# Two gated-memory phases: new orders in the tile loop, gates in two halves, the context kept for the second layer

## The chip, the cores and the metric

The program runs on one core of one Trainium2 chip. The metric is the device time of one execution in microseconds, the median of several. The core has five engines that run their own instruction lists and meet only at semaphores: PE (matrix products), DVE and POOL (elementwise work), ACT (table functions, copies), SP (issues DMAs).

## The reference

A decoder of two layers over x and a context ctx, both 128 sequences of 64 tokens of 128 numbers, in float32. Each layer adds to x in turn an attention-like block, a gated memory that reads the context, and an expert block. The change touches the gated memory alone, which both layers have (keys and values are the context itself, 4 heads of 32):

```
q = layernorm(x); k = v = ctx
ig, fg = concat(q, k, v) @ ig_kernel + ig_bias, ... @ fg_kernel + fg_bias      # 4 numbers a token each
cs = cumsum(log_sigmoid(fg)) over the tokens
log_D[s, t] = cs[s] - cs[t] + ig[t]  for t <= s, else -inf;  m = max over t
C = (q_h k_h^T / sqrt(32)) * exp(log_D - m)
h = C / (max(|sum_t C|, exp(-m)) + 1e-6) @ v_h
x = x + layernorm over the 32 of h * outnorm_weight
```

## The kernel before, in words

`phase_mlstm` runs once for each layer: for layer 0 with `scan_out`, the turned output of the scan before it, which is added to x first; for layer 1 without. The 8192 tokens are 16 groups `g` of 512 tokens (G = 16, T = 4 blocks of 128 partitions). SP's instructions, and so all DMAs here, go out in program order on one queue.

The load stage goes over the groups. SP loads x (4 buffers, `x_in`) and the context (3 buffers, `c_in`) of a group; the expert weights of the layer (4.6 MB) are put on the queue after the third group. PE turns the scan output (layer 0 only, L656) and the context (L662) by transposes; ACT copies the turned context to `ct` (L770). DVE takes statistics (`norm_stats`) and normalises the group before (`normalise`, L97); POOL takes the reciprocal root (`ln_rstd`, L91) and then centres the context head by head into `cv` (L840 to L848: a tree of sums, a scaling, a subtraction; a column of ones closes each head). PE turns the normalised x (`turn_q`), ACT copies it to `qt` (`keep_q`).

Gates are worked out for a quarter of the groups at a time, `q` = 0 to 3, inside the load stage: `gate_products` on PE (L679, L683: both gates into the banks `p_in` and `p_forget`, then one semaphore), `add_bias` on DVE (L896), `log_gates` on ACT, `maxima` on DVE (L902 to L910, scans along the tokens), `turn_back` on PE (L693), `split_maxima` (L915 to L921) and `keep_u` (L927) on DVE, `floors` on ACT. The last quarter comes after the last group.

The tile loop goes over 64 tiles, n = 4g + h, a tile being one head of one group. PE: `exponents` (L706, 8 small products into `bank_a`, two buffers), for even n `products` (L720, two heads at once), and two tiles later `weigh` (L739, into the sum banks, which are again `p_in` and `p_forget`). ACT: `decays` (L800, exponentials of a tile), and once a group `squares` (L808). DVE: `weights` (L935) for each tile; once a group `divide` (L949 to L960), which reads the four heads' sums and so frees the sum banks for the next group's first `weigh`, `sum_squares` (L965) and `add_residual` (L970, L974). POOL: once a group a multiplication by the weight (L857) and a root (L859, L861), between `sum_squares` and `add_residual`. SP stores the sum and loads a later group's x again (`load_residual`).

The order on each engine is written out by hand as loops with conditions on n; PE's and DVE's are

```
for n in range(TILES + 2):                        # PE
    if n < TILES: exponents(n); products(n) if n % 2 == 0
    if n >= 2:    weigh(n - 2)
for n in range(1, TILES + 13):                    # DVE
    weights(n); n % 4 == 1: divide((n - 5) // 4)
    n % 4 == 0: sum_squares((n - 8) // 4);  n % 4 == 3: add_residual((n - 11) // 4)
```

Of the kernel before, what the change touches and what calls it, by code (L numbers as in the profile page):

```python
# [16 lines left out]
P = 128  # L17
A, S, D = 128, 64, 128
TOK = A * S
T = 4  # L20
# [503 lines left out]
def phase_mlstm(nc, w, tag, x, ctx, out, const, eps, ahead, scan_out=None):  # L524
# [6 lines left out]
    with Phase(nc, tag) as ph:  # L531
# [9 lines left out]
        c_in = ph.sb("c_in", [P, NC, T, D])  # L541
# [31 lines left out]
        x_loaded = [ph.sem(f"x_loaded{k}") for k in range(NX)]  # L573
        c_loaded = [ph.sem(f"c_loaded{k}") for k in range(NC)]
# [4 lines left out]
                    "msum_done", "parts_done", "turned_back", "u_ready", "floor_done", "d_ready", "exp_done", "q_ready", "c_done", "pv_done", "h_read", "squared",  # L579
# [5 lines left out]
        def toks(g, t):  # L585

            return slice((g * T + t) * P, (g * T + t + 1) * P)

# [9 lines left out]
        def _(sp):  # L598
# [46 lines left out]
            sp.wait_ge(s["ahead_loaded"], 16 * len(ahead))  # L645
            for k in range(NX):
                sp.wait_ge(stored[k], 16 * (G // NX))

        @block.tensor
        def _(pe):  # L650
            def turn_inputs(g):
                if scan_out is not None:
                    if g >= 2:
                        pe.wait_ge(s["x_used"], g - 1)
                    for t in range(T):
                        last = pe.transpose(bank_a[:, g % 2, t * P:(t + 1) * P], scan_out[:, toks(g, t)], const["ident"])  # L656
                    last.then_inc(s["y_turned"], 1)
                pe.wait_ge(c_loaded[g % NC], 16 * (g // NC + 1))
# [14 lines left out]
            def gate_products(q):  # L673
                pe.wait_ge(s["q_kept"], 4 * q + 4)
                pe.wait_ge(s["c_kept"], 4 * q + 4)
                if q:
                    pe.wait_ge(s["floor_done"], q)

                pe.matmul(p_in[:, :], later_row[:, :], later[:, :], start=True, stop=False, skip_group_check=True)  # L679
                for k, rows_of in ((0, qt), (1, ct)):  # L680
                    for gate, o in ((0, p_in), (1, p_forget)):
                        for j in range(4):
                            last = pe.matmul(o[j * DH:(j + 1) * DH, :], gate_w[:, k, gate, :],  # L683
                                             rows_of[:, (q * 4 + j) * GT:(q * 4 + j + 1) * GT],
                                             start=(k == 0 and gate == 1), stop=(k == 1), skip_group_check=True)
                last.then_inc(s["gates_in"], 1)
# [9 lines left out]
            def exponents(n):  # L696
# [11 lines left out]
                last.then_inc(s["d_ready"], 1)  # L708

            def products(n):  # L710
# [4 lines left out]
                for t in range(T):  # L715
                    for k in (h, h + 1):
# [5 lines left out]
                        if t == T - 1:  # L722
                            last.then_inc(s["q_ready"], 1)

            def weigh(n):
# [3 lines left out]
                if h == 0:  # L729
                    pe.wait_ge(s["c_copied"], g + 1)  # L730
# [10 lines left out]
                last.then_inc(s["pv_done"], 1)  # L741

            pe.wait_ge(s["w_ready"], 1)
            for k in range(G + 3):
# [10 lines left out]
            pe.wait_ge(s["c_kept"], G)  # L755
            for n in range(TILES + 2):
                if n < TILES:
                    exponents(n)
                    if n % 2 == 0:
                        products(n)  # L760
                if n == 1:
                    turn_back(NQ - 1)
                if n >= 2:
                    weigh(n - 2)

        @block.scalar
        def _(act):
# [23 lines left out]
            def decays(n):  # L791
# [3 lines left out]
                act.wait_ge(s["d_ready"], n + 1)  # L795
# [14 lines left out]
            for k in range(G + 4):  # L810
                if k < G:
# [8 lines left out]
            for n in range(TILES + 10):  # L820
# [4 lines left out]
                if n % T == 3 and n >= 7 and (n - 7) // T < G:  # L825
                    squares((n - 7) // T)

        @block.gpsimd
        def _(pool):
            pool.memset(cv[:, :, :, :, :].rearrange("p g t h d -> p (g t h) d")[:, :, DH:DH + 1], 1.0)  # L830
# [3 lines left out]
            for g in range(G):  # L834
                pool.wait_ge(s["stats_done"], g + 1)
                ln_rstd(pool, spread[:, g % 2], const["minus_half"], rstd[:, g % 2]).then_inc(s["rstd_done"], 1)
# [5 lines left out]
                while half > 1:  # L842
                    half //= 2
                    pool.tensor_tensor(c_sum[:, g % 2, :, 0:half], c_sum[:, g % 2, :, 0:half], c_sum[:, g % 2, :, half:2 * half], ALU.add)
# [5 lines left out]
                                   ALU.subtract).then_inc(s["c_copied"], 1)  # L850
            pool.wait_ge(s["w_ready"], 1)
# [13 lines left out]
        def _(dve):  # L865
# [33 lines left out]
            def maxima(q):  # L899
# [5 lines left out]
                dve.drain()  # L905
                dve.scalar_tensor_tensor(u[:, :], p_in[:, :], gate_b[:, 0:1], cs[:, :], ALU.add, ALU.subtract)
# [23 lines left out]
            def weights(n):  # L930
                dve.wait_ge(s["q_ready"], n + 1)
                dve.wait_ge(s["exp_done"], n + 1)
                if n >= 3:
                    dve.wait_ge(s["pv_done"], n - 2)
# [6 lines left out]
            def divide(g):  # L941
                half = TH // 2
                dve.wait_ge(s["pv_done"], T * g + T)
# [1279 lines left out]
def build(nc, w, x, ctx, out):  # L2223
# [3 lines left out]
    xs1 = nc.dram_tensor("xs1", (ROWS, 2 * D + 2), F32, kind="Internal").ap()  # L2227
    with Phase(nc, "all") as keep:
# [19 lines left out]
        with Phase(nc, "R0") as found:  # L2248
            route = route_tiles(found, True)
            with Phase(nc, "W0") as weights:  # L2250
                wt, ahead = expert_tiles(weights, layer0)
                with Phase(nc, "L0") as l0:
# [11 lines left out]
                    phase_mlstm(nc, mlstm_weights(w, "l0"), "m0", x, ctx, x2, const, 1e-6, ahead, xn_t)  # L2264
# [3 lines left out]
        with Phase(nc, "W1") as weights:  # L2268
            route = route_tiles(weights, False)
            wt, ahead = expert_tiles(weights, layer1)  # L2270
            phase_mlstm(nc, mlstm_weights(w, "l1"), "m1", x4, ctx, x5, const, 1e-5, ahead)
# [119 lines left out]
```

## Time and profile before

| | us |
|---|---|
| median of 3 runs | 4527.4 (4527.2 to 4528.22) |
| the profiled execution | 4517.64 |
| its span, first to last instruction | 4515.8 |
| busy: PE, DVE | 3691.8 (82%), 3397.2 (75%) |
| busy: ACT, POOL | 2644.2 (59%), 1461.6 (32%) |
| mean granted clock of PE | 0.823 of 2.4 GHz |

The profile is one execution taken by the hardware profiler. Its page gives busy times and the chain of work that ended last; a timeline lists instructions of one engine, line, operation, and tiles (output<-input), merged where they follow each other (xcount), with the idle time before and what ended it in brackets. A float32 product shows as two matrix instructions. Times count from the start of the span.

### The profile page before, as it was taken

The page shows a single profiled execution, that of the slowest core. Times are in us where ns is not written, and L with a number is a line of the kernel's source. Part 1 is how long each engine was busy: PE and PEld are TensorE (multiplying, and loading weights), DVE is VectorE, ACT ScalarE, POOL GpSimd, SP SyncE. Part 2 cuts the span into 40 slices and gives each one's busy share as a digit, 9 for nine tenths or more (in the row PEclk, how much of TensorE's full clock was granted, in tenths as well). Part 3 has the DMA queues.
Part 4 walks back from the last instruction along what each step waited for, and adds up shares of the span by engine and source line. Part 5 has one row for each costly group of instructions (what it writes and reads, how often), then busy time and mean ns, then how long its engine had stood idle before and what let it go on. Part 6 is the DMA issues. An engine that isn't in the chain of part 4 may idle for free. (4 is left out here: it accounts for less than half of the span.)

```text
span 4515.8 us, 72982 instructions
## 1 busy us (share of the span) xinstructions
PE 3691.8 (82%) x22824; PEld 2264.7 (50%) x22825; DVE 3397.2 (75%) x5197; ACT 2644.2 (59%) x4967; POOL 1461.6 (32%) x1188
## 2 busy tenths in 40 slices
PE   2598989668686976999999999999999996683279
PEld 1133333347455973555555555555555553473268
DVE  5799999766443435898999999999999996666723
ACT  2676766434224755777777777777777773341045
POOL 1177776645472003110111112210111101552533
PEclk9799999865677996888898989888888887655589
DMA  1000000321122220000000000000000002211222
GB/s 46 0 1 0 0 0 0 103 66 52 57 68 60 67 78 14 6 10 7 10 10 11 8 8 10 11 8 8 10 10 11 6 3 77 59 52 40 89 85 68
DMA packets 171897, 138.76 MB, mean 31 GB/s; under 512 B 21066, under 2 KB 154971, under 8 KB 171108
## 3 DMA queue, kind: packets, MB, share of 16 engines
q1 hardware_dynamic: 157764, 104.92, 7.8%
q0 software_dynamic: 13824, 29.98, 2.1%
q8 instruction: 162, 2.65, 0.2%
q14 instruction: 147, 1.20, 0.1%
HBM read 84.15 MB, written 51.20 MB: 30 GB/s over the span
## 5 line engine op out<-in xcount | busy, mean ns | idle before, releaser
L2191 DVE COPY_PREDICATED at_tab<-at_bit,at_tab 128x1040 f32<-128x1040 int16 (+5 forms) x384 | 837.8, 2182 | 37.5 <-issue 0.5
L478 POOL TENSOR_TENSOR sc_drive<-sc_num,sc_wx 128x1024 f32<-128x1024 f32 x128 | 457.9, 3578 | 179.3 <-DVE sc_wx L497 112.5
L1860 PE MATMUL at_pa<-at_qz,at_kf 32*128 32x512 f32 x512 | 304.4, 946 | 9.7 <-ACT at_th L2012 3.4
L502 DVE TENSOR_TENSOR_SCAN sc_h<-sc_decay,sc_drive 128x1024 f32<-128x1024 f32 x128 | 291.9, 2280 | 5.7 <-POOL sc_drive L478 5.7
L2074 ACT ACTIVATE at_pr<-at_at,at_mx 128x128 f32<-128x128 f32 x1024 | 271.8, 416 | 33.9 <-DVEq L2181 27.0
L1800 POOL TENSOR_TENSOR at_xb<-at_x_in,at_bo 128x512 f32<-128x512 f32 x16 | 50.3, 3144 | 735.4 <-DVEq L2175 735.3
L1786 POOL DMA_INDIRECT at_yt<-ys,at_from_row x136 | 266.6, 1960 | 60.6 <-issue 60.6
L2027 ACT ACTIVATE at_vint<-at_pa,at_cols 128x512 int32<-128x512 f32 x256 | 176.1, 688 | 181.1 <-PE at_pa L1869 180.6
L1869 PEld LDWEIGHTS at_pa<-at_tri,at_th 128*128 128x128 f32 x2048 | 248.0, 195 | 48.2 <-issue 29.7
L91 POOL TENSOR_TENSOR at_rstd<-at_spread,all_small 128x4 f32<-128x4 f32 x16 | 16.7, 1046 | 783.2 <-DVEq L2129 783.2
L1542 ACT ACTIVATE f_hid<-f_pf,f_ws 128x128 f32<-128x128 f32 x840 | 240.7, 369 | 46.1 <-PE f_pf L1495 45.7
L1898 PE MATMUL at_at<-at_over,all_ident 128*128 128x512 f32 x512 | 263.2, 596 | 3.1 <-DVEq L2209 2.9
L1900 PE MATMUL at_at<-at_step,all_ident 128*128 128x512 f32 x512 | 262.3, 594 | 0.0
L1869 PE MATMUL at_pa<-at_tri,at_th 128*128 128x128 f32 x2048 | 254.1, 281 | 10.0 <-ACTq L2021 9.7
L394 PE MATMUL sc_kin<-sk_delta,sc_near 128*128 (+1 forms) x512 | 250.2, 612 | 7.2 <-ACTq L439 5.7
L2157 DVE TENSOR_SCALAR at_bit<-at_sh 128x1040 int16<-128x1040 int16 (+5 forms) x384 | 248.2, 646 | 8.7 <-issue 1.9
L380 PE MATMUL sc_py<-sc_hc,all_ident 128*128 128x512 f32 x512 | 246.4, 603 | 7.5 <-ACT L_xn_t L452 6.7
L1891 PE MATMUL at_at<-at_tab,all_ident 128*128 128x512 f32 x512 | 238.7, 609 | 0.0
L1879 PE MATMUL at_pa<-at_pos,at_qf 32*128 32x512 f32 x512 | 231.5, 681 | 7.4 <-ACT at_tab L2035 4.1
L2012 ACT ACTIVATE at_th<-at_pa 128x512 f32<-128x512 f32 x256 | 150.9, 597 | 141.5 <-PE at_pa L1860 137.8
L1495 PE MATMUL f_pf<-f_xt,f_ws 128*128 128x128 f32 x1680 | 228.8, 280 | 0.0
L1506 PE MATMUL f_py<-W_wt,f_hid 128*128 x1664 | 228.5, 281 | 0.0
(342 smaller groups left out, 8277.4 us busy)
## 6 DMA issues: line engine op xcount, KB each, us to landing
x<-m_x_in SPq DMA_DIRECT2D x48, 256.0 KB, 2.4
m_x_in<-x SPq DMA_DIRECT2D x48, 256.0 KB, 3.3
f_xr<-xs SPq DMA_DIRECT2D x76, 129.0 KB, 2.0
f_xr<-xs SPq DMA_DIRECT2D x140, 64.0 KB, 1.7
ys<-f_yo SPq DMA_DIRECT2D x136, 64.0 KB, 1.6
m_c_in<-in_ctx SPq DMA_DIRECT2D x32, 256.0 KB, 3.1
r_x_in<-x SPq DMA_DIRECT2D x32, 256.0 KB, 2.6
W_wt<-in_l0f_cat SPq DMA_DIRECT2D x1, 4624.0 KB, 16.7
```

What stands on the lines that cost most here:

```text
L380: last = pe.matmul(py[:, cols], const["ident"], hc[:, n % 2, cols], start=(n == 0), stop=(n == N - 1))
L394: last = pe.matmul(kin[:, cols], near[:, n, :], delta[:, bass.ds(c * CH + q * HALF, HALF)], start=False, stop=True, skip_group_check=True)
L478: pool.tensor_tensor(drive[:, s], num[:, s], wx[:, s], ALU.mult).then_inc(drive_done, 1)
L502: dve.tensor_tensor_scan(h[:, :], decay[:, n % 2], drive[:, n % 2], 0.0, ALU.mult, ALU.add)
L1786: pool.indirect_dma_start(out=yt[:, gs, c, :], out_offset=None, in_=ys[:, :], in_offset=bass.IndirectOffsetOnAxis(ap=from_row[:, gs, c:c + ...
L1860: pe.matmul(pa[:, n % 2].rearrange("p (h q) -> p h q", h=HG), kf[own, c[2], tok_of(c)], qz[own, c[2], :, tok_of(c)], start=True, stop=True ...
L1869: last = pe.matmul(pa[:, n % 2, h * P:(h + 1) * P], th[:, n * HG + h, :], tri[:, :], start=True, stop=True)
L1898: pe.matmul(at[:, n * HG:(n + 1) * HG, :], const["ident"], over[:, n * HG:(n + 1) * HG, :], start=False, stop=False, skip_group_check=True)
L1900: last = pe.matmul(at[:, n * HG:(n + 1) * HG, :], const["ident"], step[:, n * HG:(n + 1) * HG, 0:P], start=False, stop=True, skip_group_ch ...
L2074: exps = act.activation(pr[:, c, h, :], at[:, h, :], ACT.Exp, bias=mx[:, c, h:h + 1])
L2157: dve.tensor_scalar(bit[:, k % 2, :, 0:n], sh[:, c, :, 0:n], 2 << k, None, ALU.bitwise_and)
L2191: dve.copy_predicated(tab[:, c, :, 0:n], bit[:, k % 2, :, 0:n], tab[:, c, :, 1 << k:W])
```

## The change

It has four parts. (1) Layer 0 stores the turned context `ct` and the centred context `cv` of each group to memory, after its load stage; layer 1 loads them and neither turns nor centres. (2) `gate_products` handles one gate at a time: the forget gate first, the input gate one step later, each with a semaphore of its own. (3) In the tile loop PE's order is by pairs of tiles, with `exponents` of a second head ahead of `weigh`; on DVE `divide` comes before the tile's `weights`, and `sum_squares`, `add_residual`, and ACT's `squares` come at earlier tiles. (4) `d_ready`, `q_ready` and `pv_done` count each row half of the last product, so waits on them ask for twice the number.

```diff
+        first = scan_out is not None
+        c_in = ph.sb("c_in", [P, NC, T, D]) if first else None
 # SP: load(g)
                 sp.dma_start(x_in[:, g % NX], src[g]).then_inc(x_loaded[g % NX], 16)
+                if not first:
+                    sp.dma_start(ct[:, g * GT:(g + 1) * GT], context[0][g]).then_inc(ct_loaded[g // 4], 16)
+                    return
...
+            def keep_context(g):
+                sp.wait_ge(s["c_kept"], g + 1)
+                sp.wait_ge(s["c_copied"], g + 1)
+                sp.dma_start(context[0][g], ct[:, g * GT:(g + 1) * GT]).then_inc(s["c_stored"], 16)
+                sp.dma_start(context[1][g], flat_v(g)).then_inc(s["c_stored"], 16)
...
+            if not first:
+                for g in range(G):
+                    sp.dma_start(flat_v(g), context[1][g]).then_inc(cv_loaded[g // 4], 16)
             for g in range(NX):
                 load_residual(g)
             for g in range(G):
+                if first:
+                    keep_context(g)
                 sp.wait_ge(s["summed"], g + 1)
...
 # PE
-            def gate_products(q):
...
+            def gate_products(q, gate):
+                o = (p_in, p_forget)[gate]
+                if gate == 1:
+                    pe.wait_ge(s["q_kept"], 4 * q + 4)
+                    pe.wait_ge(s["c_kept"], 4 * q + 4) if first else pe.wait_ge(ct_loaded[q], 16 * 4)
+                    if q:
+                        pe.wait_ge(s["forget_done"], q)
+                else:
+                    if q:
+                        pe.wait_ge(s["floor_done"], q)
+                    pe.matmul(o[:, :], later_row[:, :], later[:, :], start=True, stop=False, skip_group_check=True)
...
+                last.then_inc(s["gates_in"] if gate == 1 else s["inputs_in"], 1)
...
                     if k == 4 * q + 6:
-                        gate_products(q)
+                        gate_products(q, 1)
+                    if k == min(4 * q + 7, G + 2):
+                        gate_products(q, 0)
...
-            for n in range(TILES + 2):
+            for n in range(0, TILES + 2, 2):
                 if n < TILES:
                     exponents(n)
-                    if n % 2 == 0:
-                        products(n)
-                if n == 1:
+                    products(n)
+                if n % NH == 2:
+                    exponents(n + 1)
+                if n == 0:
+                    exponents(n + 1)
                     turn_back(NQ - 1)
                 if n >= 2:
                     weigh(n - 2)
+                    if n % NH == 0 and n < TILES:
+                        exponents(n + 1)
+                    weigh(n - 1)
...
 # ACT
-                if n % T == 3 and n >= 7 and (n - 7) // T < G:
-                    squares((n - 7) // T)
+                if n % T == 2 and n >= 6 and (n - 6) // T < G:
+                    squares((n - 6) // T)
 # POOL
+                if first:
+                    centre_context(g)
 # DVE, maxima(q)
+                dve.wait_ge(s["inputs_in"], q + 1)
                 dve.scalar_tensor_tensor(u[:, :], p_in[:, :], gate_b[:, 0:1], cs[:, :], ALU.add, ALU.subtract)
...
             for n in range(1, TILES + 13):
+                if n % T == 1 and 5 <= n and (n - 5) // T < G:
+                    divide((n - 5) // T)
                 if n < TILES:
                     weights(n)
-                if n % T == 1 and n >= 5 and (n - 5) // T < G:
-                    divide((n - 5) // T)
-                if n % T == 0 and n >= 8 and (n - 8) // T < G:
-                    sum_squares((n - 8) // T)
-                if n % T == 3 and n >= 11 and (n - 11) // T < G:
-                    add_residual((n - 11) // T)
+                if n % T == 1 and 9 <= n and (n - 9) // T < G:
+                    add_residual((n - 9) // T)
+                if n % T == 3 and 7 <= n and (n - 7) // T < G:
+                    sum_squares((n - 7) // T)
...
```

## Rows read from the trace of the kernel before

**Rows 1.** Table by stretches: stretch, length, busy time of each engine, clock, DMA share, GB/s.
```profile
3837.00:3910.00 73.00, 44.48 (x239) 27.28 (x239) 59.35 (x195) 26.92 (x43) 60.75 (x99) 0.66 0.32 92
...
3949.00:4077.00 128.00, 106.44 (x2240) 95.36 (x2240) 82.80 (x210) 58.12 (x238) 65.38 (x42) 0.50 0.19 54
```

**Rows 2.** Timeline, DVE: first and last `divide` of layer 0, then layer 1.
```profile
1010.42 0.15 DVE L949 SCALAR_TENSOR_TENSOR m_den<-m_p_in,m_floor 128x8 f32<-128x8 f32 x1
...
1147.55 0.17 DVE L949 SCALAR_TENSOR_TENSOR m_den<-m_p_in,m_floor 128x8 f32<-128x8 f32 x1 [0.19 <-issue]
...
3947.48 0.15 DVE L949 SCALAR_TENSOR_TENSOR m_den<-m_p_in,m_floor 128x8 f32<-128x8 f32 x1
...
4083.67 0.17 DVE L949 SCALAR_TENSOR_TENSOR m_den<-m_p_in,m_floor 128x8 f32<-128x8 f32 x1 [0.19 <-issue]
```

**Rows 3.** Timeline, PE in layer 1's loop: start, length, instructions, idle before.
```profile
4071.02 1.13 PE L720 MATMUL m_pb<-m_qt,m_ct 32*64 32x64 f32 x32
...
4072.08 0.64 PE L739 MATMUL m_p_in<-m_cv,m_cm 64*64 64x33 f32 x8
...
4073.07 0.43 PE L706 MATMUL m_pa<-m_mt_b,m_minus_pick 128*64 128x64 bf16 x8
...
4073.43 0.64 PE L739 MATMUL m_p_in<-m_cv,m_cm 64*64 64x33 f32 x8
...
4074.43 0.43 PE L706 MATMUL m_pa<-m_mt_b,m_minus_pick 128*64 128x64 bf16 x8
...
4077.46 0.64 PE L739 MATMUL m_p_in<-m_cv,m_cm 64*64 64x33 f32 x8 [1.54 <-DVEq L961]
```

**Rows 4.** Timeline of the same period, DVE and POOL.
```profile
4071.18 0.68 DVE L970 TENSOR_TENSOR m_hb<-m_hb,m_hrstd 128x512 f32<-128x512 f32 x1
...
4071.94 1.60 DVE L974 TENSOR_TENSOR m_x_in<-m_x_in,m_hb 128x512 f32<-128x512 f32 x1
...
4073.75 0.42 DVE L935 SCALAR_TENSOR_TENSOR m_cm<-m_pb,m_dm 128x256 f32<-128x256 f32 x1 [0.22 <-issue]
...
4074.09 0.67 DVE L965 TENSOR_REDUCE m_msq<-m_sq 128x16 f32<-128x512 f32 x1
...
4074.99 0.42 DVE L935 SCALAR_TENSOR_TENSOR m_cm<-m_pb,m_dm 128x256 f32<-128x256 f32 x1 [0.22 <-issue]
...
4075.24 2.91 POOL L861 TENSOR_TENSOR m_hrstd<-m_hrstd,m_half_h 128x16 f32<-128x16 f32 x1
...
4075.33 0.15 DVE L949 SCALAR_TENSOR_TENSOR m_den<-m_p_in,m_floor 128x8 f32<-128x8 f32 x1
```

**Rows 5.** Timeline, DVE in layer 1's load stage.
```profile
3836.63 0.87 DVE L81 BATCH_NORM_STATS2 m_stats<-m_x_in 128x6 f32<-128x128 f32 x4 [7.50 <-DMA m_x_in<-x]
...
3839.64 0.88 DVE L81 BATCH_NORM_STATS2 m_stats<-m_x_in 128x6 f32<-128x128 f32 x4
...
3908.64 1.65 DVE L97 TENSOR_SCALAR m_qn<-m_x_in,m_mean_var,m_rstd 128x128 f32<-128x128 f32 x4 [2.29 <-POOL m_rstd L91]
```

**Rows 6.** Timeline: DVE and PE at layer 0's gates, then DVE at layer 1's.
```profile
968.27 0.75 DVE L896 TENSOR_SCALAR m_forget<-m_p_forget,m_gate_b 128x512 f32<-128x512 f32 x1
...
972.42 0.69 DVE L902 SCALAR_TENSOR_TENSOR m_soft<-m_forget,m_soft 128x512 f32<-128x512 f32 x1 [2.03 <-ACT m_soft L783]
...
979.26 0.75 DVE L921 SCALAR_TENSOR_TENSOR m_mt_b<-m_mt_part,m_part_of,m_mt_rest 128x512 bf16<-128x512 bf16 x1
...
982.20 1.94 PE L683 MATMUL m_p_in<-L_xn_t,m_gate_w 128*32 128x512 f32 x8
...
983.90 1.93 PE L683 MATMUL m_p_forget<-L_xn_t,m_gate_w 128*32 128x512 f32 x8
...
988.77 0.75 DVE L896 TENSOR_SCALAR m_forget<-m_p_forget,m_gate_b 128x512 f32<-128x512 f32 x1 [7.52 <-PE m_p_forget L683]
...
3925.83 0.75 DVE L896 TENSOR_SCALAR m_forget<-m_p_forget,m_gate_b 128x512 f32<-128x512 f32 x1 [5.95 <-PE m_p_forget L683]
```

**Rows 7.** Waits of DVE in layer 0's load stage: total us, times, longest.
```profile
DVE m_x_in L882 <- PE m_pa L656: 9.0, 3, 3.9
```

More of the change, by code:

```diff
@@ L521, in _, with phase_mlstm @@
             chunks(dve, chunk)
-def phase_mlstm(nc, w, tag, x, ctx, out, const, eps, ahead, scan_out=None):
+def phase_mlstm(nc, w, tag, x, ctx, out, const, eps, ahead, context, scan_out=None):
     SCALE = float(DH) ** -0.5
@@ L573, in phase_mlstm @@
         x_loaded = [ph.sem(f"x_loaded{k}") for k in range(NX)]
+        ct_loaded, cv_loaded = [[ph.sem(f"{n}_loaded{q}") for q in range(NQ)] for n in ("ct", "cv")]
         c_loaded = [ph.sem(f"c_loaded{k}") for k in range(NC)]
@@ L587, in toks, with flat_v @@
             return slice((g * T + t) * P, (g * T + t + 1) * P)
+        def flat_v(g):
+            return cv[:, g].rearrange("p t h d -> p (t h d)")
         def product_bank(h):
@@ L657, in turn_inputs @@
                     last.then_inc(s["y_turned"], 1)
+                if not first:
+                    return
                 pe.wait_ge(c_loaded[g % NC], 16 * (g // NC + 1))
@@ L671, in turn_q @@
                 last.then_inc(s["q_turned"], 1)
-            def gate_products(q):
[L674 to L679, printed above, removed]
-                for k, rows_of in ((0, qt), (1, ct)):
[L681 to L686, printed above, removed]
+            def gate_products(q, gate):
[9 more added lines that the diff above has]
+                    pe.matmul(o[:, :], later_row[:, :], later[:, :], start=True, stop=False, skip_group_check=True)
+                for k, rows_of in ((0, qt), (1, ct)):
+                    for j in range(4):
+                        last = pe.matmul(o[j * DH:(j + 1) * DH, :], gate_w[:, k, gate, :],
+                                         rows_of[:, (q * 4 + j) * GT:(q * 4 + j + 1) * GT],
+                                         start=(k == 0 and gate == 1), stop=(k == 1), skip_group_check=True)
+                last.then_inc(s["gates_in"] if gate == 1 else s["inputs_in"], 1)
             def turn_back(q):
@@ L729, in weigh @@
                 if h == 0:
-                    pe.wait_ge(s["c_copied"], g + 1)
+                    pe.wait_ge(s["c_copied"], g + 1) if first else pe.wait_ge(cv_loaded[g // 4], 16 * 4)
                     if g:
@@ L810, in _ @@
             for k in range(G + 4):
-                if k < G:
+                if k < G and first:
                     keep_c(k)
@@ L833, in _, with centre_context @@
             pool.drain()
-            for g in range(G):
-                pool.wait_ge(s["stats_done"], g + 1)
-                ln_rstd(pool, spread[:, g % 2], const["minus_half"], rstd[:, g % 2]).then_inc(s["rstd_done"], 1)
+            def centre_context(g):
                 pool.wait_ge(c_loaded[g % NC], 16 * (g // NC + 1))
@@ L843, in _ @@
                     half //= 2
-                    pool.tensor_tensor(c_sum[:, g % 2, :, 0:half], c_sum[:, g % 2, :, 0:half], c_sum[:, g % 2, :, half:2 * half], ALU.add)
+                    pool.tensor_tensor(c_sum[:, g % 2, :, 0:half], c_sum[:, g % 2, :, 0:half],
+                                       c_sum[:, g % 2, :, half:2 * half], ALU.add)
                     pool.drain()
@@ L850, in _ @@
                                    ALU.subtract).then_inc(s["c_copied"], 1)
+            for g in range(G):
+                pool.wait_ge(s["stats_done"], g + 1)
+                ln_rstd(pool, spread[:, g % 2], const["minus_half"], rstd[:, g % 2]).then_inc(s["rstd_done"], 1)
+                if first:
+                    centre_context(g)
             pool.wait_ge(s["w_ready"], 1)
@@ L2227, in build @@
     xs1 = nc.dram_tensor("xs1", (ROWS, 2 * D + 2), F32, kind="Internal").ap()
+    context = [nc.dram_tensor(n, shape, F32, kind="Internal").ap()
+               for n, shape in (("ctx_t", (G, D, GT)), ("ctx_v", (G, P, T * NH * (DH + 1))))]
     with Phase(nc, "all") as keep:
@@ L2263, in build @@
                         phase_scan(nc, w, xn_t, const, delta, split, guard)
-                    phase_mlstm(nc, mlstm_weights(w, "l0"), "m0", x, ctx, x2, const, 1e-6, ahead, xn_t)
+                    phase_mlstm(nc, mlstm_weights(w, "l0"), "m0", x, ctx, x2, const, 1e-6, ahead, context, xn_t)
                 phase_route(nc, layer0, "r0", x2, xs0, const, True, wt, route)
@@ L2270, in build @@
             wt, ahead = expert_tiles(weights, layer1)
-            phase_mlstm(nc, mlstm_weights(w, "l1"), "m1", x4, ctx, x5, const, 1e-5, ahead)
+            phase_mlstm(nc, mlstm_weights(w, "l1"), "m1", x4, ctx, x5, const, 1e-5, ahead, context)
             phase_route(nc, layer1, "r1", x5, xs1, const, False, wt, route)
```

28 lines of the change are left out of this document (16 added, 12 removed).

## The prediction, made before the result was known

> **What bounds the kernel now.** I read the page first. By it no engine is the bound of the whole program, and its chain of waits lies in the last expert stage, which the change doesn't touch; so I went on by stretches. The two gated-memory phases lie at about 859 to 1160 and 3812 to 4098 us; nothing else is edited. Each has three stretches with limits of their own, and the table by stretches gives them [rows 1].
>
> The loop over 64 tiles (16 groups of 4 heads). In 128 us of layer 1's loop PE is busy 106 us, DVE 83, ACT 58, POOL 65, and PE's granted clock is 0.50, the 1.2 GHz level, all the way. Busy 83% is nearly a bound; the rest is one stall a group. The starts of the first and the last `divide` of each loop are 137.13 and 136.19 us apart over 15 periods: 9.14 and 9.08 us [rows 2]. PE's rows of one period [rows 3] show its content: two heads' `products` 1.06 (4071.02 to 4072.08), `weigh` 0.99, `exponents` 0.36 (4073.07 to 4073.43), the next `weigh` 1.00 (to 4074.43). After the group's last `weigh` PE has one `exponents` and one `products`, 1.42 us, and then stands 1.54 us: it waits for `divide`, which has to empty the two sum banks. `divide` starts only at 4075.33, 0.90 after that `weigh` ended, because DVE runs `sum_squares` (4074.09) and `weights` (4074.99) first [rows 4]; from its start to PE's next `weigh` it is 2.13 us.
>
> Layer 1's load stage. DVE waits 7.50 us for the fourth x group, which lies behind the expert weights' load, starts at 3836.63 and ends its last `normalise` at 3908.64 + 1.65 = 3910.29 [rows 5]. That last one had waited 2.29 us for POOL's reciprocal root, which sits in POOL's order behind the centring of the context. POOL is busy 61 of 73 us there, DVE 59 [rows 1].
>
> The gates between them. After the last load DVE stands 7.52 us (layer 0) and 5.95 us (layer 1) for `gate_products`, which computes both gates before it tells anybody [rows 6]. In layer 0's load stage DVE waited three times for PE, 9.0 us in all and 3.9 at most, for the turned scan output that PE brings only after the same products [rows 7].
>
> **The change part by part.**
>
> The loop. PE's new order has `exponents` of the heads 4g and 4g+2 in front, and those of 4g+3 move into the gap before the `weigh` that waits for `divide`. `divide` moves in front of that tile's `weights`, `sum_squares` in front by one tile, `add_residual` by two. From the `weigh` that `divide` releases (4077.46 in the old rows) PE now has: `weigh` 1.00 twice, `exponents` 0.36, `products` 1.06, `weigh` 0.99, `exponents` 0.36, `weigh` 1.00 = 5.77. Then `divide` starts: nothing is ahead of it on DVE, so I add 0.2 for the semaphore (estimate, from DVE's 0.19 to 0.22 idle before released work [rows 2, 4]), and 2.13 to the next `weigh`: 8.10 us. In that gap PE has 0.36 + 1.06 + 0.36 = 1.78 of work for 2.33 us, so 0.55 of stall stays.
> The edit has its own wait: what is queued behind `divide` on DVE is `weights`, `add_residual`, `weights`, and PE's third `weigh` waits for the last. I let `weights` start with PE's `weigh`, at 4077.46; by [rows 4] it is 0.34 from a `weights` to the next work (4074.99 to 4075.33), 0.76 between the passes of `add_residual`, 1.81 from the second to the next `weights` (4071.18, 4071.94, 4073.75), and 0.42 for that: 4080.79. PE comes to that `weigh` at 4077.46 + 3.42 = 4080.88. The two paths tie; I take 8.15. ACT (58 of 128 us) is no path. Gain over 15 periods: 137.13 - 122.25 = 14.9 and 136.19 - 122.25 = 13.9, together 28.8. Bounds: 7.6, if the whole remaining stall went, and 8.8, if `sum_squares`' 0.67 came onto the path too: gains of 45 and 9. Tail and start of the loops I leave as they are.
>
> Context from memory in layer 1. It takes away 128 PE transposes, 32 ACT copies and POOL's centring; x and turned context come in with one DMA each, the centred one in 16 DMAs after the x loads. What is late next is DVE. One round of statistics and `normalise` that POOL did not delay took 3836.63 to 3839.64, 3.01 us [rows 5]. From 3836.63: 13.4 rounds to the last `normalise` 40.4; three `add_bias` of 0.95 (0.75 by its row and the drain with its 0.2) 2.9; two times maxima and their split, 972.42 to 980.01 or 7.6 each, 15.2 [rows 6]; two short copies and log waits 1.3 (the log arrives 4.15 after `add_bias` starts, DVE has 3.96 of work till then; the copies move an eighth of the columns of a 0.75 us pass: estimate). 59.8, so 3896.4 instead of 3910.3: 13.9 earlier. Then a new wait: the third maxima started at once before, as the log had come during POOL's delay; now it waits as in layer 0, 2.03 us [rows 6]. 11.9 remain. Bounds: 6 (DVE keeps half of its disturbed passes) and 15 (the log wait goes too).
> Its loads: 512 KB per 3.0 us is 171 GB/s; the stage moved 92 GB/s at a DMA share of 0.32, so 288 would be a full share [rows 1]. The centred context (4.1 MB) is issued behind the last x load and ahead of the residual loads; at that rate it takes 14 us, and its first use is some 25 us off. Cover gone, it would cost what it is late, up to 15. POOL's memset that goes lay beside DMA waits: 0.
> The stores in layer 0: 32 DMAs, 8.3 MB, behind the load stage on SP's queue, between residual loads and stores of x. The loop's DMA share is 0.19 at 54 GB/s; 64 GB/s more bring it to about 0.42. A residual load is issued three groups, over 24 us, ahead of its use, and the last pair of stores before the last group's sum. I take 0; bounds 0 and +5 (one pair of stores at the full-share rate, 1.9 us, in front of the last x store, and the same again of issue).
>
> Gates in two parts. The forget half needs two of four blocks, 1.70 each at the lower clock level (982.20 to 983.90), and no longer waits for `floors`. DVE's wait after the last quarter's turn-back becomes 2 x 1.70 - 0.1 = 3.3: 4.2 less in layer 0, 2.6 less in layer 1 [rows 6]. The input half runs under ACT's log and DVE's scan, which take longer. Bounds 0 and 10 together (clock up or the input half late).
> In layer 0's load stage the scan output's turn stands behind one half instead of both, 3.4 instead of 6.8 us, which covers nearly all of the three waits [rows 7]; but the input half now stands in front of the next group's turn and makes a new one there. I take half of the 9.0, 4.5 less; bounds 0 and 9.
>
> Counting a tile's `weigh`, `products` and `exponents` in both row halves adds semaphore increments on matmuls that are there anyway: 0.
>
> Sum: 28.8 + 11.9 + 4.2 + 2.6 + 4.5 = 52.0. The profiled execution took 4517.64 us (span 4515.8 and 1.8 around it), 9.8 less than the median shown, 4527.4; it would come to 4466. I carry the difference to the median: 4527.4 - 52.0 = 4475.
>
> A weighing of the clock: rows 1 show the loop's PE at 1.2 GHz while it was busy 83% of 128 us. The Trainium skill, TensorE: Matmul & The Clock Gate, What's actually happening, says that the clock is halved by default and that an engine kept busy is let up to 2.4 GHz. By that a denser loop could come up; by the row it stays. It is the second rival.
>
> **The rivals.**
> 1. The load stage of layer 1 or `add_residual` takes part of it back. For: `add_residual`'s second pass takes 1.60 beside POOL and now lies on the path; DMA has to bring 1.9 times the bytes per us. Against: the tie above, a share of 0.6. Period 8.5 (10 less gained) and 0.6 us per group in the load stage (8 less): 4493.
> 2. The denser loop is granted the upper level. For: the stall falls from 1.54 to 0.55. Against: a whole loop at 0.50. The DVE path then bounds: 2.13 + 3.33 to the third `weigh`, then at best half of 0.99 + 0.36 + 1.00, and 0.2: 6.8 us, 39 more: 4436.
> 3. Slower: `add_residual`, moved to two tiles behind `sum_squares`, waits for POOL. The root arrives 4078.15 - 4074.09 = 4.06 after `sum_squares` starts [rows 4]. In the new order that start lies about 3.75 behind the release of `weigh`, so the root is there at 7.8; `add_residual` comes at 8.15 + 0.34. If POOL is late by more than 0.7, DVE stands, `weights` stands behind it, and PE's third `weigh` behind that: 30 us for each us. It makes the kernel slower once POOL is 0.7 + 52/30 = 2.4 us late; at 3 us, 69 back: 4544. Against: POOL's root took 2.91 in the row and POOL is half idle.
> 4. The order of instructions does not do what it says, PE's wait only moves to another semaphore: loops 0, the rest 23.2: 4504.
>
> **How the numbers follow.** Forecast 0.70, rival 1 0.15, rival 2 0.06, rival 4 0.05, rival 3 0.04. The range takes in the forecast with its term bounds partly used (loop period 7.9 to 8.5, gates and load stages half-way to their bounds) and rival 1, and leaves out the others: 4453 to 4498. Against 0.2% (9 us, what this kernel's timing can tell from no change): faster 0.95, same 0.02, slower 0.03.
>
> **What would show it.** In the changed kernel's rows: `divide` 8.1 to 8.2 us apart, PE's stall before the first `weigh` about 0.5; layer 1's last `normalise` some 60 us behind the fourth group's statistics and DVE never waiting for POOL there; a wait of about 2 us for the log before the third maxima; DVE's wait for the last forget gates about 3.3. It would be wrong if DVE's `add_residual` shows waits for POOL, if the statistics wait for x's DMA after the first four groups, if the loop's clock leaves 0.50, or if periods stay above 8.6.

## The result, and the profile after

The changed kernel took 4464.95 us (median of 4 runs, 4461.55 to 4474.41) against 4527.81 us for the kernel before, run beside it (4 runs, 4527.2 to 4531.01): a ratio of 0.9863, interval 0.9846 to 0.988, or 54 to 70 us less. Forecast were 4475 us and 52. The profiled execution took 4464.12 us (span 4462.3).

The table by stretches of the changed kernel (columns as in [rows 1]): layer 1's load stage from its fourth group of statistics to its last `normalise`, layer 1's loop, layer 0's loop.

```profile
3812.37:3872.32 59.95, 34.62 (x183) 17.81 (x183) 50.68 (x196) 17.39 (x26) 13.28 (x13) 0.64 0.56 187
...
3908.00:4029.00 121.00, 110.81 (x2352) 99.16 (x2346) 88.15 (x222) 63.38 (x247) 68.38 (x45) 0.50 0.21 59
...
1000.00:1120.00 120.00, 110.22 (x2344) 98.78 (x2340) 87.87 (x220) 63.34 (x247) 68.03 (x45) 0.50 0.37 119
```

POOL has fallen from 61 of 73 us to 13 of 60 in the load stage. In the loop PE is busy 92% instead of 83%, and its clock is still 0.50. The context's stores bring layer 0's loop to a DMA share of 0.37, and its loop is no longer than layer 1's. The starts of the first and last `divide` of each layer, as in [rows 2]:

```profile
999.56 0.17 DVE L995 SCALAR_TENSOR_TENSOR m_den<-m_p_in,m_floor 128x8 f32<-128x8 f32 x1 [1.93 <-PE m_p_forget L768]
...
1120.35 0.17 DVE L995 SCALAR_TENSOR_TENSOR m_den<-m_p_in,m_floor 128x8 f32<-128x8 f32 x1 [1.12 <-PE m_p_forget L768]
...
3907.90 0.17 DVE L995 SCALAR_TENSOR_TENSOR m_den<-m_p_in,m_floor 128x8 f32<-128x8 f32 x1 [1.93 <-PE m_p_forget L768]
...
4029.05 0.17 DVE L995 SCALAR_TENSOR_TENSOR m_den<-m_p_in,m_floor 128x8 f32<-128x8 f32 x1 [1.12 <-PE m_p_forget L768]
```

120.79 and 121.15 us for 15 periods: 8.07 each but for the first (7.89), the last (7.57) and a few of 8.14 to 8.42. One period of layer 1 (timeline of PE, PE's weight loads as PEld, DVE and POOL), against [rows 3, 4]:

```profile
3980.63 0.43 PE L734 MATMUL m_pa<-m_mt_b,m_minus_pick 128*64 128x64 bf16 x8
...
3980.78 0.17 DVE L995 SCALAR_TENSOR_TENSOR m_den<-m_p_in,m_floor 128x8 f32<-128x8 f32 x1 [0.99 <-PE m_p_forget L768]
...
3982.92 0.64 PE L768 MATMUL m_p_in<-m_cv,m_cm 64*64 64x33 f32 x8 [0.44 <-DVEq L1007]
3982.96 0.42 DVE L981 SCALAR_TENSOR_TENSOR m_cm<-m_pb,m_dm 128x256 f32<-128x256 f32 x1 [0.22 <-issue]
...
3983.30 0.68 DVE L1016 TENSOR_TENSOR m_hb<-m_hb,m_hrstd 128x512 f32<-128x512 f32 x1
...
3983.51 1.60 POOL L902 TENSOR_TENSOR m_hb<-m_hb,m_norm_w 128x512 f32<-128x512 f32 x1 [0.97 <-ACT m_sq L846]
...
3984.06 1.60 DVE L1020 TENSOR_TENSOR m_x_in<-m_x_in,m_hb 128x512 f32<-128x512 f32 x1
...
3984.77 0.43 PE L734 MATMUL m_pa<-m_mt_b,m_minus_pick 128*64 128x64 bf16 x8
...
3985.88 0.76 DVE L981 SCALAR_TENSOR_TENSOR m_cm<-m_pc,m_dm 128x256 f32<-128x256 f32 x2 [0.21 <-issue]
...
3986.35 0.51 PEld L768 LDWEIGHTS m_p_in<-m_cv,m_cm 64*64 64x64 f32 x8 [0.28 <-DVE m_cm L981]
...
3987.69 2.91 POOL L906 TENSOR_TENSOR m_hrstd<-m_hrstd,m_half_h 128x16 f32<-128x16 f32 x1
...
3988.85 0.17 DVE L995 SCALAR_TENSOR_TENSOR m_den<-m_p_in,m_floor 128x8 f32<-128x8 f32 x1 [0.99 <-PE m_p_forget L768]
...
3991.37 0.68 DVE L1016 TENSOR_TENSOR m_hb<-m_hb,m_hrstd 128x512 f32<-128x512 f32 x1
```

`divide` now starts 0.15 us after PE has gone on from the `weigh` that releases it (3980.63); PE's stall is 0.44 instead of 1.54. The third `weigh` (3986.35) waits for `weights`, which stand behind `add_residual`: its first load into PE stands 0.28, and PE's products end 0.16 before it (3985.13 and the 1.06 that two heads' `products` take). The two `weigh` behind the release, which now follow each other directly, take 1.85 (3982.92 to 3984.77), where [rows 3] have 0.99 and 1.00 for one. POOL's root ends at 3990.60, 0.77 ahead of `add_residual`.

Layer 1's load stage and last gates, then layer 0's last gates (timeline of DVE), against [rows 5, 6]:

```profile
3812.37 0.88 DVE L81 BATCH_NORM_STATS2 m_stats<-m_x_in 128x6 f32<-128x128 f32 x4 [8.89 <-DMA m_x_in<-x]
...
3871.21 1.11 DVE L97 TENSOR_SCALAR m_qn<-m_x_in,m_mean_var,m_rstd 128x128 f32<-128x128 f32 x4 [0.19 <-issue]
...
3874.41 0.69 DVE L947 SCALAR_TENSOR_TENSOR m_soft<-m_forget,m_soft 128x512 f32<-128x512 f32 x1 [2.09 <-ACT m_soft L821]
...
3886.63 0.75 DVE L941 TENSOR_SCALAR m_forget<-m_p_forget,m_gate_b 128x512 f32<-128x512 f32 x1 [3.38 <-PE m_p_forget L711]
...
978.28 0.75 DVE L941 TENSOR_SCALAR m_forget<-m_p_forget,m_gate_b 128x512 f32<-128x512 f32 x1 [3.38 <-PE m_p_forget L711]
```

And DVE's waits for the turned scan output in all of layer 0's load stage (total us, times, longest), against [rows 7], which hold a part of that stage; the whole has 10.5, 5, 3.9 before:

```profile
DVE m_x_in L927 <- PE m_pa L678: 2.5, 5, 1.3
```

By stretches, from each phase's first memset on DVE to the first `divide`, to the last, and whole phases (us, one profiled execution each; the last seven rows are the experiments):

| kernel | layer 0 to first divide | its loop | layer 1 to first divide | its loop | both phases |
|---|---|---|---|---|---|
| before | 154.60 | 137.13 | 135.61 | 136.19 | 593.5 |
| changed | 143.43 | 120.79 | 119.40 | 121.15 | 533.0 |
| loop order alone | 154.11 | 120.75 | 135.23 | 121.15 | 559.3 |
| gates alone | 145.21 | 137.1 | 133.20 | 136.21 | 581.7 |
| context alone | 149.42 | 137.11 | 124.87 | 136.29 | 577.8 |
| context alone, again | 149.66 | | 124.99 | | 578.4 |
| before, again | 150.42 | | 135.74 | | 589.5 |
| products ahead | 144.56 | 112.55 | 119.55 | 112.26 | 517.1 |
| products ahead, residual split | 143.68 | 106.17 | 118.97 | 105.88 | 504.0 |

### The profile page after: what moved, and what is told of

It is laid out like the page before. It is cut to its first block and busy times, and to the rows that moved or that the text cites. A ratio compares the mean times of both kernels' runs of the same rounds, so it can differ in the third digit from the quotient of the medians.

```text
span 4462.3 us, 72667 instructions
## 1 busy us (share of the span) xinstructions
PE 3672.8 (82%) x22760; PEld 2244.3 (50%) x22761; DVE 3389.9 (76%) x5197; ACT 2640.9 (59%) x4951; POOL 1400.4 (31%) x1075
## 3 DMA queue, kind: packets, MB, share of 16 engines
q1 hardware_dynamic: 158532, 117.77, 8.8%
## 5 line engine op out<-in xcount | busy, mean ns | idle before, releaser
L2120 ACT ACTIVATE at_pr<-at_at,at_mx 128x128 f32<-128x128 f32 x1024 | 271.8, 417 | 31.4 <-DVEq L2227 24.5
```

Of the source, the lines that this page charges most:

```text
L2120: exps = act.activation(pr[:, c, h, :], at[:, h, :], ACT.Exp, bias=mx[:, c, h:h + 1])
```

## The experiments

**The three parts, each alone.** `loop_only` is the kernel before with the change's loops and row-half counts, `gates_only` with its `gate_products`, `ctx_only` with its stores and loads. The core of each edit:

```diff
 loop_only
-            for n in range(TILES + 2):
+            for n in range(0, TILES + 2, 2):
...
+                if n % T == 1 and 5 <= n and (n - 5) // T < G:
+                    divide((n - 5) // T)
 gates_only
-            def gate_products(q):
+            def gate_products(q, gate):
 ctx_only
+                if not first:
+                    sp.dma_start(ct[:, g * GT:(g + 1) * GT], context[0][g]).then_inc(ct_loaded[g // 4], 16)
```

> The kernel before with the loop's new order and the counting by row halves alone; gates and context as before. The changed kernel's loops took 120.79 and 121.15 us between first and last divide (137.13 and 136.19 before) and 0.9 us less each behind the last divide. Theory (the loop's part stands by itself): the same 16.3 + 15.0 + 1.8 = 33 us, about 4495; divide 8.07 us apart, clock 0.50. Rival (some of the loops' gain belongs to the loads and stores that the other parts moved, or to ACT and POOL entering the loop with less behind them): period nearer 8.4, about 4505. If the stages outside the gated memory, 7 us longer in the changed kernel's profile, are longer because of the context's tensors in memory, they are as before here; if it is scatter between executions, they are anywhere within some us.

> The kernel before with the gates in two parts alone. Theory: layer 0's load stage 6.9 us shorter (DVE's three waits for the turned scan output gone), its last quarter 3.4 shorter, layer 1's last quarter 2.6 to 3.2 shorter, layer 1's load stage unchanged, since POOL's centring sets its end: 13 us in all, about 4515. Rival (the shortening of layer 0's load stage is not the gates' doing): only the two last quarters, 6.3 us, about 4521.5.

> The kernel before with the context stored by the first layer and loaded by the second, alone. Theory: layer 1's load stage 11.8 us shorter to the third maxima and 0.9 shorter at its start; the last gate wait, undivided here, as in layer 0 before, 7.5 instead of 5.95, so 1.6 of it goes again; 11 us, about 4517, with layer 0 and all else as before. Rival (the stores and loads cost time that the changed kernel's gates or loops hid): layer 0's loop or the stages behind it longer by some us, over 4520. The stages outside the gated memory tell whether the 7 us that they were longer in the changed kernel come with the context's tensors.

Measured beside the kernel before on one chip (median 4520.66 of 19 runs, 4511.95 to 4532.15): loops 4485.89, ratio 0.9911 (0.989 to 0.9931); gates 4509.04, 0.9974 (0.996 to 0.9987); context 4509.37, 0.9974 (0.9963 to 0.9985). By the table the new loop orders, without the other parts, give all of the 31.4 us that the loops lost. Gates and context meet in layer 1: alone they take 2.4 and 10.7 from its first stretch, together 16.2. With the context alone DVE waits four times for the undivided gates, 8.4 us in all, where the kernel before has one wait of 5.95 [rows 6] and the changed kernel one of 3.38. The last of the four is 6.59, less than the 7.5 expected (`ctx_only`, DVE):

```profile
3912.31 0.75 DVE L928 TENSOR_SCALAR m_forget<-m_p_forget,m_gate_b 128x512 f32<-128x512 f32 x1 [6.59 <-PE m_p_forget L707]
```

The other three, 1.8 in all, lie inside the load stage, where DVE in the kernel before waited for POOL instead (6.1 us in 6 waits from the fourth statistics on). From the fourth statistics to the last `normalise` it takes 61.85 us with the context alone and 59.95 with the halves too. The 5.2 us by which `ctx_only` is shorter in layer 0's load stage, which it does not edit, fit neither theory; the last pair of runs is about them.

**Each order of the loop alone.** `dve_order` takes DVE's order into the kernel before, `pe_order` PE's:

```diff
 dve_order
+                if n % T == 1 and 5 <= n and (n - 5) // T < G:
+                    divide((n - 5) // T)
                 if n < TILES:
                     weights(n)
 pe_order
+                    if n % NH == 0 and n < TILES:
+                        exponents(n + 1)
+                    weigh(n - 1)
```

> The kernel before with DVE's new order alone (divide in front of weights, sum_squares a tile earlier, add_residual two), and ACT's squares a tile earlier for it. Theory (the prediction's terms are separate): divide starts about 0.2 us after the group's last weigh instead of 0.90, period 9.14 - 0.70 = 8.44, 21 us less over both loops. Rival (the new DVE order pays only with PE's new order, since weights, now behind divide, holds the next weigh): period 8.8 or more.

> The kernel before with PE's new order alone (exponents of two heads ahead, one pair in the gap), counted in row halves. Theory: one exponents, 0.36 us, goes from the path into the gap, period 9.14 - 0.36 = 8.78, 11 us less over both loops; with DVE's order alone it adds up to the 1.07 us of both. Rival (divide and the weights behind it are late for the third weigh, so that nothing is gained): 9.05 to 9.15.

Periods 8.38 and 8.29; 4498.59 and 4498.67 us in one run each. So DVE's order gives 0.77, near its 0.70, but PE's gives 0.85 instead of 0.36. Both together give 1.07, not 0.77 + 0.85: the gains overlap, and the theory of separate terms falls. The timeline of `pe_order` (DVE, PE and POOL) shows why:

```profile
4015.32 0.68 DVE L972 TENSOR_REDUCE m_msq<-m_sq 128x16 f32<-128x512 f32 x1
...
4017.28 0.42 DVE L942 SCALAR_TENSOR_TENSOR m_cm<-m_pb,m_dm 128x256 f32<-128x256 f32 x1 [1.29 <-ACT m_dm L807]
4017.63 0.15 DVE L956 SCALAR_TENSOR_TENSOR m_den<-m_p_in,m_floor 128x8 f32<-128x8 f32 x1
...
4019.76 0.64 PE L740 MATMUL m_p_in<-m_cv,m_cm 64*64 64x33 f32 x8 [0.83 <-DVEq L968]
...
4020.57 1.27 POOL L864 TENSOR_TENSOR m_hb<-m_hb,m_norm_w 128x512 f32<-128x512 f32 x1 [1.18 <-ACT m_sq L815]
...
4021.61 0.43 PE L706 MATMUL m_pa<-m_mt_b,m_minus_pick 128*64 128x64 bf16 x8
...
4022.46 0.69 DVE L981 TENSOR_TENSOR m_x_in<-m_x_in,m_hb 128x512 f32<-128x512 f32 x1
```

With PE's order `sum_squares` is over (4016.00) before the group's last `weigh` is (4017.08), without being moved, and `divide` starts 0.55 behind that `weigh` instead of 0.90. DVE's order then has only the rest of that to win. The 0.85 are thus 0.36 for the `exponents`, 0.35 for the earlier `divide`, and 0.14 because two `weigh` in a row take 1.85 (4019.76 to 4021.61) and not 1.99. With both orders the third `weigh`'s wait of 0.16 takes that last part back. PE stands 0.83 here, 0.44 with both, and 0.78 with DVE's order alone (PE):

```profile
4018.77 0.64 PE L739 MATMUL m_p_in<-m_cv,m_cm 64*64 64x33 f32 x8 [0.78 <-DVEq L961]
```

**What POOL's delay costs.** Both kernels put one more instruction, whose result is not used, into POOL's chain in front of the changed kernel's root: `pool_late3` this one, `pool_late05` an `ALU.add` in its place.

```diff
+                pool.tensor_tensor(late[:, :], msq[:, g % 2], half_h[:, :], ALU.pow)
+                pool.drain()
```

> The changed kernel with one more power of 2.91 us on POOL between sum_squares and the root (its result is not used); with the 0.14 us gap behind it, POOL's root comes 3.05 us later. In the changed kernel's trace the root ends 0.77 us before add_residual begins. Theory (the third rival's price: what POOL is late beyond its margin is paid by every group): late by 2.28 us, period 8.07 + 2.28 = 10.35, add_residual waits 2.3 us for POOL in every group, 68 us over the 30 periods, about 4533, as slow as the kernel before. Rival (the stall hides in PE's other waits): a period under 9.5, under 4510.

> The changed kernel with one more short addition on POOL in the same place, 0.22 us and 0.14 us behind it (its result is not used). Theory (nothing is paid inside the margin of 0.77 us): period 8.07 and add_residual without a wait for POOL, 4465 within the scatter. Rival (the margin is smaller than the rows show, or POOL's second pass, moved, meets DVE's): period over 8.15.

4534.68 and 4464.47 us in one run each, beside 4520.74 for the kernel before (7 runs); periods 10.43 and 8.08. The DVE timeline of `pool_late3`:

```profile
4013.73 0.17 DVE L998 SCALAR_TENSOR_TENSOR m_den<-m_p_in,m_floor 128x8 f32<-128x8 f32 x1 [0.98 <-PE m_p_forget L769]
...
4018.61 0.69 DVE L1019 TENSOR_TENSOR m_hb<-m_hb,m_hrstd 128x512 f32<-128x512 f32 x1 [2.27 <-POOLq L910]
...
4024.16 0.17 DVE L998 SCALAR_TENSOR_TENSOR m_den<-m_p_in,m_floor 128x8 f32<-128x8 f32 x1 [0.99 <-PE m_p_forget L769]
```

The wait is 2.27 in the row, the period 2.36 longer, for 2.28 expected. The third rival's mechanism and price are real, and the margin of 0.77 is what kept it away: 0.36 us more cost nothing.

**Which path binds.** `residual_split` moves the second pass of `add_residual` behind the second `weights`:

```diff
+            def add_scaled(g):
                 dve.wait_ge(x_loaded[g % NX], 16 * (G // NX + g // NX + 1))
...
+                if n % T == 2 and 10 <= n and (n - 10) // T < G:
+                    add_scaled((n - 10) // T)
```

> The changed kernel with add_residual's second pass (1.60 us) moved behind the second weights, so that PE's third weigh no longer stands behind it. Theory (the tie is slightly in DVE's disfavour: the third weigh waits about 0.16 us for weights): period 7.9, 5 us less over both loops. Rival (PE's path through divide alone sets the period, the 0.16 us is slack): 8.05 to 8.10.

Period 7.91, loops 117.79 and 117.77, 4458.95 us in one run. The 0.16 us was on the path: of the two that tied in the prediction, DVE's was the longer. PE's third `weigh` (3969.32) now starts with no wait, and only the stall for `divide` is left. The moved pass takes 1.17 instead of 1.60 (PE, POOL and DVE):

```profile
3966.06 0.64 PE L768 MATMUL m_p_in<-m_cv,m_cm 64*64 64x33 f32 x8 [0.45 <-DVEq L1007]
...
3966.65 1.60 POOL L902 TENSOR_TENSOR m_hb<-m_hb,m_norm_w 128x512 f32<-128x512 f32 x1 [1.14 <-ACT m_sq L846]
...
3967.63 1.17 DVE L1022 TENSOR_TENSOR m_x_in<-m_x_in,m_hb 128x512 f32<-128x512 f32 x1
...
3968.26 1.13 PE L749 MATMUL m_pb<-m_qt,m_ct 32*64 32x64 f32 x32
3969.32 0.64 PE L768 MATMUL m_p_in<-m_cv,m_cm 64*64 64x33 f32 x8
```

**Without the stall.** `products_ahead` fills PE's gap, and `products_split` adds the split to it:

```diff
+                    if n + 2 < TILES:
+                        products(n + 2)
+                    if n > 2:
+                        weigh(n - 2)
...
+                if n < TILES:
+                    weights(n)
                 if n % T == 1 and 5 <= n and (n - 5) // T < G:
```

> The changed kernel with PE's products of the next group's first two heads moved into the gap before the weigh that waits for divide, the exponents of both first heads together, and DVE's weights in front of divide again. Theory (one PE stall of about 0.5 a group is left, and PE's gap is what counts): the next group's products fill the gap, the period falls to PE's content or to ACT's path through exponents, 7.5 to 7.7 us instead of 8.07, 15 periods twice: 11 to 17 us less than the changed kernel, 4448 to 4454. Rival (the changed loop is bound by DVE's path, weights, add_residual, weights, which ties with PE's): the period stays at 7.95 to 8.1, 4461 to 4465, and PE's waits turn from divide to the weights.

> The kernel with the next group's products in PE's gap (period 7.48, PE busy 96% of it, one wait of 0.30 us a group left, for the weights behind add_residual), and add_residual's second pass moved behind the second weights. Theory (that wait goes and nothing but PE's content at 1.2 GHz is left): period 7.18, 9 us less over both loops than the 4445 of the kernel with the products ahead, about 4436; the granted clock stays 0.50 with PE at 100%. Rival 1 (POOL's root, which ended 0.1 us ahead of add_residual there, is now late and holds the cycle): 7.35 to 7.48, 4440 to 4445. Rival 2 (a PE without a pause is granted the upper level): period under 6.9, below 4428.

4445.19 us, ratio to the kernel before 0.9828 (0.9808 to 0.9848), period 7.48; and 4431.03 us, 0.9802 (0.9785 to 0.9818), period 7.11. Both beat the changed kernel's 0.9863, `products_ahead` with an interval that just touches the other's (0.9846); the rows decide there, with loops 8.2 and 8.9 us shorter. The period of `products_ahead` is the theory's, and its only wait left for another engine is the one that the rival names, for `weights` behind `add_residual` (PE):

```profile
3955.57 0.64 PE L768 MATMUL m_p_in<-m_cv,m_cm 64*64 64x33 f32 x8 [0.30 <-DVE m_cm L990]
```

In `products_split` that wait is gone too. POOL's root is late by 0.23 there, but the period is 7.11, as short as the theory had it (7.18), so it doesn't hold the cycle. The table by stretches of both loops, then the timeline of DVE:

```profile
3900.00:3995.00 95.00, 94.41 (x2136) 86.90 (x2131) 75.77 (x205) 55.04 (x227) 59.20 (x40) 0.50 0.26 72
1010.00:1100.00 90.00, 90.00 (x2028) 83.07 (x2024) 71.65 (x187) 52.11 (x216) 55.45 (x37) 0.50 0.45 142
```

```profile
3966.14 0.69 DVE L1025 TENSOR_TENSOR m_hb<-m_hb,m_hrstd 128x512 f32<-128x512 f32 x1 [0.23 <-POOLq L916]
```

PE is busy 94.41 of 95 and 90.00 of 90 us, as the profile models the ends of its products, and its clock stays at 1.2 GHz: what is left of the loop is PE's own content at that clock.

**Two profiles again.** The kernel before and `ctx_only`, unedited:

> The kernel before itself, profiled once more. In its first trace layer 0 takes 154.6 us from the memset at its start to the first divide; in the trace of the kernel with the stored context alone, whose layer 0 load stage has the same order, 149.4, with the first quarter's gate products at the upper clock level from the first one on. Theory (the clock comes up earlier or later from one execution to the next): a second trace of the same kernel differs in this stretch by some us, and in the stages outside the gated memory too (second routing 219.0, first routing 234.0, attention and first experts 2415 in the first trace). Rival (the clock follows the program): 154.6 again within 0.5.

> The kernel with the stored context alone, profiled once more. Theory (chance of the execution): the stretch from layer 0's start to the first divide lies anywhere between 149 and 155 us, not tied to 149.4; layer 1's, 124.9 in the first trace, within 1 us. Rival (the clock follows the program): 149.4 again within 0.5, and the 5.2 us in layer 0 belong to the change of the context.

4520.8 and 4511.73 us, one run each. To the first `divide` of layer 0 the kernel before took 150.42 us here and 154.60 in its first profile; layer 1's 135.74 and 135.61 agree. The theory holds for the kernel before; `ctx_again` came out at 149.66, within what its rival expected, so that pair's times alone decide nothing. Its rows do differ: the first quarter's first block of gate products took 1.07 us in one profile and 1.93 in the other. The first quarter's gate products (PE) in the kernel before, first profile:

```profile
898.28 1.93 PE L683 MATMUL m_p_in<-L_xn_t,m_gate_w 128*32 128x512 f32 x8
899.99 1.93 PE L683 MATMUL m_p_forget<-L_xn_t,m_gate_w 128*32 128x512 f32 x8
901.70 1.52 PE L683 MATMUL m_p_in<-m_ct,m_gate_w 128*32 128x512 f32 x8
```

and in its second:

```profile
899.98 1.93 PE L683 MATMUL m_p_in<-L_xn_t,m_gate_w 128*32 128x512 f32 x8
901.69 1.29 PE L683 MATMUL m_p_forget<-L_xn_t,m_gate_w 128*32 128x512 f32 x8
902.80 1.03 PE L683 MATMUL m_p_in<-m_ct,m_gate_w 128*32 128x512 f32 x8
```

A block of eight products takes 1.93 us at the lower clock level (granted clock 0.50 from 898.28 to 901.70) and 1.03 at the upper one (1.00 from 902.80 to 904.60 in the second profile). The same program's clock came up one block earlier. In the last quarter it came up two blocks earlier, and DVE's wait there, 7.52 in [rows 6], was 5.90 (second profile, PE and DVE):

```profile
983.25 1.46 PE L683 MATMUL m_p_forget<-L_xn_t,m_gate_w 128*32 128x512 f32 x8
984.54 1.03 PE L683 MATMUL m_p_in<-m_ct,m_gate_w 128*32 128x512 f32 x8
...
986.51 0.75 DVE L896 TENSOR_SCALAR m_forget<-m_p_forget,m_gate_b 128x512 f32<-128x512 f32 x1 [5.90 <-PE m_p_forget L683]
```

Over all profiles with the old layer 0 gates (the two of before, both of `ctx_only`, `loop_only`, `dve_order` 148.46, `pe_order` 152.94) the stretch is 148.5 to 154.6, mean 151.4; over the seven with the new gates (`pool_late05` 144.59, `pool_late3` 144.77, `residual_split` 144.89 and four in the table) 143.4 to 145.2, mean 144.5. The gates are worth 6.9 us there, not the 11.2 of one pair of profiles.

## Why the prediction was right

The mechanism held in each stretch, in part with errors that cancelled. By stretches (loops, tails, layer 1, layer 0) the gain is 31.4 + 1.8 + 16.2 + 6.9 = 56.3 us for the 52.0 forecast, within the timed 54 to 70. `pool_late05`, whose period is the changed kernel's, was also 56.3 below the kernel before of its own chip.

- The loop: forecast 8.15 a period and 28.8 us; 8.07 and 31.4. The stall was 0.44 to 0.5 for the 0.55 forecast, clock 0.50 as said. That the period came out to 1% is luck in part. PE's path was summed 0.19 too long (8.10; `residual_split`, where it alone binds, shows 7.91): 0.15 since two `weigh` in a row were put at 2.00 and take 1.85, the rest mostly the semaphore, 0.15 for 0.2. DVE's path, put 0.09 below PE's in the sum, is 0.16 above it and gives most of that back. The total of the two orders would have come out as separate terms too (0.70 + 0.36 = 1.06), but not what each is worth: alone each gives about three quarters of both (`dve_order`, `pe_order`).
- The tail, from the last `divide` to the next phase: left as it was; it lost 0.9 us a layer, 15.0 to 14.1.
- Layer 1's load stage: 59.8 us from the fourth statistics forecast, 59.95 measured; log wait 2.03 forecast, 2.09 measured; third maxima 11.75 earlier for 11.9. The 11.9 stood under the context, but the context alone leaves 61.85: the last 1.9 need the gates' halves, since undivided gates bring waits into that stage that the sum has no term for. DVE waits there neither for POOL nor, after the fourth group, for x. Not counted: 0.9 at the stage's start.
- Last gates: DVE's wait 3.38 in both layers for 3.3. In layer 1 that is 2.6 less than before, as forecast, and 3.2 less than with the context alone. In layer 0 the 4.2 came from the 7.52 of one profile; over the seven profiles with the old gates the wait was 5.9 to 7.5, 6.4 on average, so 3.1 less.
- Layer 0's load stage: 4.5 forecast with half of PE's waits left, as a new wait in front of the next turn. By the averages above, the stretch with the last gates lost 6.9 for the 8.7 forecast: 3.9 up to the last `normalise` and 3.0 behind it. DVE's waits for the turned output, over the whole stage, were 7.9 to 11.4 in the seven profiles with the old gates and 2.3 to 4.8 in those with the new; the 2.5 of the changed kernel's profile is a low one. They are 2.3 and 2.5 where the second block of the first three forget halves took 1.2 to 1.5 us, and 4.3 to 4.8 where it took 1.8 to 1.9, as in `gates_only`. So the clock level fits the difference; no run tried it by itself.
- Stores, centred loads and counting by halves: 0 each, as forecast. Layer 0's loop with the stores alone is 137.11, without them 137.13.
- The carried difference: the 9.8 us between the profiled execution and the median of before were scatter (19 runs of it cover 20 us). So were the 7 us by which everything outside the two phases was longer in the changed kernel's profile: it took 3922.3 us in the first profile of before, but 3929.5 in the second, and 3929.3 in the changed one.

Rival 1 (`add_residual` or the load stage takes back) had the right place in the loop and 0.16 us of its 0.35, and nothing of its 0.6 a group in the load stage; rival 2 (clock) fell, at 92% and at 100% busy; rival 3 was right in mechanism and price, wrong in the condition; rival 4 fell.

## What to carry to other kernels

Add up one period's path from release to release and compare it with the second longest path: here that gave the period to 1%, with errors of up to 0.2 us in the paths, while two moves that shorten the same wait were worth 0.77 and 0.85 alone and 1.07 together. A wait that an edit moves next to has a margin that can be read from two rows (end of the releaser, start of the user), and the price beyond it is the full delay in each period. Where an engine's clock level is not steady in a stretch, take the stretch from several profiles before splitting its gain into causes.

## What the runs showed of the hardware

PE's clock: in the loop of `products_split` PE was busy 90.00 of 90 us, in products of 32 to 128 rows and 33 to 64 columns, at a granted clock of 0.50 throughout, the 1.2 GHz level; over the changed kernel's layer 1 load stage, with PE busy 58%, it was 0.64. The Trainium skill, TensorE: Matmul & The Clock Gate, What's actually happening, has a busy engine let up to 2.4 GHz. This case's loops don't agree, from 83% to 100%, and the measurement decides here. No run shows why they stay at the lower level.

DVE beside POOL: the second pass of `add_residual` took 1.60 us beside POOL's multiplication by the weights in the changed kernel (3984.06), 0.69 in `pe_order` (4022.46), where that multiplication was over; POOL's took 1.60 and 1.27. The Trainium skill, GPSIMD Engine Reference, 1. Specifications, says that GpSimd's way to the memory is shared with VectorE, whose instructions with two inputs there contend; the rows agree. They also show which of the two is held: the one that starts later. A DVE pass that starts behind POOL's multiplication ends 0.55 us after it, whether they overlap for 1.05 (3984.06, 1.60 long) or for 0.62 (3967.63, 1.17 long), as if most of its 0.69 began only when POOL was done. The first pass, which starts ahead of POOL's (3983.30), keeps its 0.68, and POOL's multiplication is longer instead (1.60 for 1.27). That multiplication waits for ACT's `squares` alone (3983.51), not for `sum_squares`. The 0.9 lie on DVE's path in the changed loop, but of them only the 0.16 by which that path is the longer cost time (`residual_split`).
